# Expert weights split during the last attention rounds, and 71 expert tiles for 72

## The diff under test

The buffers that are last read by the attention's last product (queries, keys, values, probabilities and others) now lie on the right side of SBUF, and the two fp16 weight arrays take their place while the loop still runs. The maxima of the weights go through DRAM to all partitions during the loop. Four parts are loaded at the start of the last round with scores, the others behind all other transfers of SyncE; the splits stand one to a slot in the next two rounds. The routing block keeps the tile table alone, in operations over all experts at once. The number of expert tiles is no longer rounded up to a multiple of 8: 71 for 72.

```diff
@@ attention: SyncE
+                def load_part(n):
+                    e, k = parts[n]
+                    if n == 0:
+                        sp.wait_ge(w_red, 12)
+                    if n >= RB:
+                        sp.wait_ge(part_lo, n - RB + 1)
+                    sp.dma_start(raw[:, n % RB, :].rearrange("p (c f) -> p c f", c=2 if k < 2 else 4), w_src[k][e]).then_inc(part_in[n % RB], 16)
                 def body(b):
+                    if isinstance(b, int) and b == 3:
+                        sp.wait_ge(wm_ready, 2)
+                        sp.dma_start(wm_d.rearrange("(p k) -> p k", k=3), wm[:]).then_inc(wm_out, 16)
+                        sp.wait_ge(wm_out, 16)
+                        sp.dma_start(wm_all[:], wm_d.unsqueeze(0).to_broadcast([P, 3 * P])).then_inc(wm_in, 16)
+                    if isinstance(b, int) and b == B - 1:
+                        for part in range(RB):
+                            load_part(part)
                 iterations(sp, body)
+                for part in range(RB, len(parts)):
+                    load_part(part)
@@ attention: slots of the splits (round, slot)
+        raw = w_raw[:].rearrange("p a (b n) -> p (a b) n", n=1024)
+        part_at = {(B, s): s - 1 for s in range(1, 14)}
+        part_at.update({(B + 1, s): 13 + s for s in range(11)})
@@ attention: ScalarE
+                def split_hi(n):
+                    if n == 0:
+                        act.wait_ge(pv_done, 16 * B)
+                        act.wait_ge(scale_step, SCALE_STEPS)
+                    act.wait_ge(part_in[n % RB], 16 * (n // RB + 1))
+                    k = parts[n][1]
+                    sc.activation(part_of("hi", n), raw[:, n % RB, :], ACT.Copy, scale=R["w_scale"][:, k:k + 1]).then_inc(part_hi, 1)
                 def body(b):
                     for s in range(16):
+                        if isinstance(b, int) and (b, s) in part_at:
+                            split_hi(part_at[b, s])
@@ attention: VectorE
+                def split_lo(n):
+                    dve.wait_ge(part_hi, n + 1)
+                    k = parts[n][1]
+                    ve.scalar_tensor_tensor(out=part_of("lo", n), in0=raw[:, n % RB, :], scalar=R["w_scale"][:, k:k + 1],
+                                            in1=part_of("hi", n), op0=ALU.mult, op1=ALU.subtract).then_inc(part_lo, 1)
                 def body(b):
                     for s in range(16):
+                        if isinstance(b, int) and (b, s) == (2, 15):
+                            partial_max()
+                        if isinstance(b, int) and (b, s) == (B - 2, 0):
+                            scales()
+                        if isinstance(b, int) and (b, s) in part_at:
+                            split_lo(part_at[b, s])
@@ tiles_of
-    n = KE * T // TE + E - 1
-    return -(-n // U) * U
+    return KE * T // TE + E - 1
@@ route: VectorE
-                for n in range(len(parts)):
-                    split_lo(n)
-                    e = n % E
-                    if 0 < n < E:
-                        chain(ve.tensor_tensor(tb[:, e:e + 1], tb[:, e - 1:e], ntile[:, e - 1:e], ALU.add))
...
+                chain(ve.tensor_tensor(pairs[:], earlier[:], ntile[:].unsqueeze(1).to_broadcast([P, E, E]), ALU.mult))
+                chain(ve.reduce_sum(tb[:], pairs[:], AX_X))
+                chain(ve.tensor_tensor(reached[:, :, 1:], iota[:, E:].unsqueeze(2).to_broadcast([P, NTL, E - 1]),
+                                       tb[:, 1:].unsqueeze(1).to_broadcast([P, NTL, E - 1]), ALU.is_ge))
+                chain(ve.tensor_scalar(jump[:], ntile[:], float(-TE), float(RT), ALU.mult, ALU.add))
+                chain(ve.tensor_tensor(moved[:, :, 1:], reached[:, :, 1:], jump[:, 0:E - 1].unsqueeze(1).to_broadcast([P, NTL, E - 1]), ALU.mult))
+                chain(ve.reduce_sum(off_f[:], moved[:, :, 1:], AX_X))
+                chain(ve.scalar_tensor_tensor(out=R["tile_off"][:], in0=iota[:, E:], scalar=float(TE), in1=off_f[:], op0=ALU.mult, op1=ALU.add))
+                chain(ve.reduce_sum(e_f[:], reached[:, :, 1:], AX_X))
                 chain(ve.tensor_scalar(R["tile_e"][:], e_f[:], float(WE), None, ALU.mult))
@@ build
+            W.update(until_last_product(nc, over))
             prepare_weights(nc, W, x, w_qkv, b_qkv, w_out, b_out, gamma, beta, xn2_d, table_d, sum_d, cleared)
+            over.close()
+            for part in ("hi", "lo"):
+                R[part] = weights.enter_context(nc.sbuf_tensor(f"we_{part}", [P, E * WE], F16, side="right"))
+            attention(nc, W, R, x, y_d, x2_d, xn2_d, table_d, sum_d, qk_d, mt_d, wm_d, router, w_src, w_max, (cleared, 16 * clears(T)))
```

More of the change, by code:

```diff
@@ L272, with attention @@
 BANK = {(kind, i): n % NB for n, (_, kind, i, _) in enumerate(USES)}
-def attention(nc, W, x, y_d, x2_d, xn2_d, table_d, sum_d, qk_d, mt_d, router, w_src, w_max, cleared):
+def attention(nc, W, R, x, y_d, x2_d, xn2_d, table_d, sum_d, qk_d, mt_d, wm_d, router, w_src, w_max, cleared):
     B = x.shape[0]
@@ L291, in attention @@
         y = sb("y", [P, 4, 256])
[L292 to L297, removed]
+        z, z_hi, z_lo, qk_hi, qk_lo, probs = (W[n] for n in ("z", "z_hi", "z_lo", "qk_hi", "qk_lo", "probs"))
         mx = sb("mx", [P, 2, 16])
@@ L337, in attention, with part_of @@
         sp_passed, pool_passed, dve_passed = sem("sp_passed"), sem("pool_passed"), sem("dve_passed")
+        wm, wm_all = sb("wm", [P, 3]), sb("wm_all", [P, 3 * P])
+        wm_ready, wm_out, wm_in, scale_step = sem("wm_ready"), sem("wm_out"), sem("wm_in"), sem("scale_step")
+        raw = w_raw[:].rearrange("p a (b n) -> p (a b) n", n=1024)
+        parts = [(e, k) for e in range(E) for k in range(3)]
+        part_in, part_hi, part_lo = [sem(f"part_in{k}") for k in range(RB)], sem("part_hi"), sem("part_lo")
+        part_at = {(B, s): s - 1 for s in range(1, 14)}
+        part_at.update({(B + 1, s): 13 + s for s in range(11)})
+        def part_of(which, n):
+            e, k = parts[n]
+            return R[which][:, e * WE + k * 1024:e * WE + (k + 1) * 1024]
         x_in, xp_in, yp_in = sem("x_in"), sem("xp_in"), sem("yp_in")
@@ L938, in _, with partial_max, scales, chain @@
                 }
+                def partial_max():
+                    dve.wait_ge(w_red, 12)
+                    ve.reduce_max(wm[:], w_max[:].rearrange("p (k n) -> p k n", k=3), AX_X).then_inc(wm_ready, 1)
+                    dve.wait_ge(wm_ready, 1)
+                    ve.tensor_scalar(wm[:], wm[:], 2.0 ** -100, None, ALU.max).then_inc(wm_ready, 1)
+                def scales():
+                    count = [0]
+                    def chain(ins):
+                        count[0] += 1
+                        ins.then_inc(scale_step, 1)
+                        dve.wait_ge(scale_step, count[0])
+                    inv = R["w_scale"]
+                    dve.wait_ge(wm_in, 16)
+                    chain(ve.reduce_max(wm[:], wm_all[:].rearrange("p (n k) -> p k n", k=3), AX_X))
+                    chain(ve.tensor_scalar(wm[:].bitcast(I32), wm[:].bitcast(I32), 23, None, ALU.arith_shift_right))
+                    chain(ve.tensor_scalar(wm[:].bitcast(I32), wm[:].bitcast(I32), 23, None, ALU.logical_shift_left))
+                    chain(ve.reciprocal(inv[:], wm[:]))
+                    chain(ve.tensor_scalar(R["g_scale"][:], wm[:, 0:1], 2.0 ** -13 / XS, None, ALU.mult))
+                    chain(ve.tensor_scalar(R["u_scale"][:], inv[:, 0:1], 2.0 ** -16 / XS, None, ALU.mult))
+                    chain(ve.tensor_scalar(R["y_scale"][:], wm[:, 0:1], wm[:, 1:2], 2.0 ** -10, ALU.mult, ALU.mult))
+                    chain(ve.tensor_scalar(R["y_scale"][:], R["y_scale"][:], wm[:, 2:3], None, ALU.mult))
+                    chain(ve.tensor_tensor(R["y_scale2"][:], R["y_scale"][:], R["y_scale"][:], ALU.mult))
+                    chain(ve.tensor_scalar(inv[:], inv[:], 2.0 ** 13, None, ALU.mult))
+                def split_lo(n):
[3 more added lines that the diff above has]
+                                            in1=part_of("hi", n), op0=ALU.mult, op1=ALU.subtract).then_inc(part_lo, 1)
                 def body(b):
@@ L963, in _, with until_last_product, sb @@
                 iterations(dve, body)
+                dve.wait_ge(part_lo, len(parts))
+def until_last_product(nc, ctx):
+    def sb(name, shape, dt=F32R):
+        return ctx.enter_context(nc.sbuf_tensor(name, shape, dt, side="right"))
+    return {
+        "wq_hi": sb("wq_hi", [P, 2, 768]), "wq_lo": sb("wq_lo", [P, 2, 768]), "v_aug": sb("v_aug", [P, 4, NH, VW], F32),
+        "q_st": sb("q_st", [P, G, SLOTS, 512]), "k_st": sb("k_st", [P, G, SLOTS, 512]),
+        "z": sb("z", [P, 4, 256], F32), "z_hi": sb("z_hi", [P, 2, 512]), "z_lo": sb("z_lo", [P, 2, 512]),
+        "qk_hi": sb("qk_hi", [P, 4, 512]), "qk_lo": sb("qk_lo", [P, 4, 512]), "probs": sb("probs", [P, 2, HG, 512], F32),
+    }
 def shared(nc, ctx):
@@ L987 @@
 WE = 3 * 1024
+SCALE_STEPS = 10
 XS = 1024.0
@@ L998, in tiles_of, with route @@
```

(101 more changed lines are left out.)

6 lines of the change are left out of this document (1 added, 5 removed).

## The program it belongs to

```python
def attn(x):                       # x: 16 batches of 512 rows, 256 wide; 16 heads of 16
    xn = layernorm(x) * gamma + beta
    q, k, v = split_heads(xn @ W_qkv.T + b_qkv)
    ctx = softmax(q @ k.T / sqrt(16)) @ v
    return x + ctx @ W_out.T + b_out

def ffn(x):                        # 8192 rows, 8 experts, hidden width 512, 2 experts a row
    probs = softmax(x @ router)
    w, idx = top_k(probs, 2); w = softmax(w)
    for e in range(8):
        y[e] = (silu(x @ gate[e]) * (x @ up[e])) @ down[e]
    return sum of w * y over the two chosen experts of each row

x = x + layernorm(attn(layernorm(x)))
x = x + layernorm(ffn(layernorm(x)))
```

## Baseline

| | us |
|---|---|
| median of 3 runs | 2162.01 |
| lowest and highest | 2149.11, 2164.16 |
| the profiled execution's own time | 2148.18 |
| its span | 2146.6 |
| PE busy | 1728.2 (81%) |
| DVE busy | 1358.1 (63%) |
| ACT busy | 1049.1 (49%) |
| POOL busy | 867.0 (40%) |

### One profiled run, no edit

How to read it: one execution, slowest core, us unless ns; L and a number is a source line. 1 busy time by engine, 2 the same in 40 slices (tenths; PEclk the granted TensorE clock), 3 DMA queues, 4 the chain that set the end, 5 groups by cost and what they waited for, 6 DMA issues and landing times. The chain is left out here.

```text
span 2146.6 us, 40794 instructions
## 1 busy us (share of the span) xinstructions
PE 1728.2 (81%) x11479; PEld 1081.3 (50%) x11479; DVE 1358.1 (63%) x2849; ACT 1049.1 (49%) x1882; POOL 867.0 (40%) x1107
## 2 busy tenths in 40 slices
PE   2678888888988989998998888301999999999940
PEld 1333344444444444444444443301888888888840
DVE  5567877888888788888788875335333333333328
ACT  1145456556565656655666655123444444444425
POOL 3001111334323324433333333531566666666648
PEclk9588798999899899989889997555999999999975
DMA  5445545445455455454645531136598667666748
GB/s 163 124 115 174 185 118 129 135 116 159 105 138 150 106 135 150 123 140 115 156 107 129 149 96 51 50 100 171 88 169 166 122 102 100 104 98 105 104 81 273
DMA packets 249117, 273.78 MB, mean 128 GB/s; under 512 B 123168, under 2 KB 186784, under 8 KB 248864
## 3 DMA queue, kind: packets, MB, share of 16 engines
q1 hardware_dynamic: 178096, 154.92, 30.4%
q0 software_dynamic: 45424, 87.85, 19.8%
q10 hardware_dynamic: 25472, 29.36, 4.3%
HBM read 138.98 MB, written 114.16 MB: 118 GB/s over the span
## 5 line engine op out<-in xcount | busy, mean ns | idle before, releaser
L774 ACT ACTIVATE a_probs<-stp 128x512 f32<-128x512 f32 x1024 | 573.5, 598 | 513.9 <-PE stp L682 509.8
L954 DVE TENSOR_REDUCE a_mx<-sm 128x1 f32<-128x512 f32 x1024 | 680.4, 683 | 214.2 <-PE sm L674 212.0
L674 PE MATMUL sm<-k_st,q_st 48*128 48x512 f32 x1024 | 473.0, 515 | 119.5 <-DVE a_mx L954 81.9
L682 PE MATMUL stp<-q_st,k_st 50*128 50x512 f32 x1024 | 462.9, 514 | 25.3 <-DMA q_st<-mt_d 22.9
L674 PEld LDWEIGHTS sm<-k_st,q_st 48*128 48x128 f32 x1024 | 189.1, 204 | 490.5 <-DVE a_mx L954 306.9
L652 PE MATMUL cacc<-a_probs,v_aug 128*32 128x512 f32 x2048 | 310.3, 681 | 1.3 <-ACT a_probs L774 1.2
L1356 DVE SCALAR_TENSOR_TENSOR e_h<-ps_u,u_scale,e_sg 128x512 f32<-128x512 f32 x144 | 108.1, 751 | 305.4 <-PE ps_u L1274 305.4
L1244 POOL DMA_INDIRECT sum_d<-e_yw,e_pair x144 | 230.3, 1599 | 172.2 <-ACT e_yw L1330 144.2
L1272 PE MATMUL ps_g<-e_x_t,we_hi 128*128 128x256 f16 x576 | 157.6, 274 | 63.8 <-DMA e_x_t<-e_xg 63.5
L682 PEld LDWEIGHTS stp<-q_st,k_st 50*128 50x128 f32 x1024 | 184.7, 202 | 42.9 <-issue 18.2
L1319 ACT ACTIVATE e_sg<-ps_g,g_scale 128x512 f32<-128x512 f32 x144 | 99.0, 687 | 189.9 <-PE ps_g L1274 186.1
(11 more groups left out here) (206 smaller groups left out, 2996.1 us busy)
## 6 DMA issues: line engine op xcount, KB each, us to landing
qk_d<-a_qk_hi SPq DMA_DIRECT2D x256, 128.0 KB, 2.4
q_st<-qk_d SPq DMA_DIRECT2D x128, 192.0 KB, 3.4
k_st<-qk_d SPq DMA_DIRECT2D x128, 192.0 KB, 4.3
qk_d<-a_qk_lo SPq DMA_DIRECT2D x128, 128.0 KB, 3.9
y_d<-a_y POOLq DMA_DIRECT2D x16, 512.0 KB, 4.7
a_xp<-in_L_attn_hidden_states POOLq DMA_DIRECT2D x16, 512.0 KB, 8.2
a_yp<-y_d POOLq DMA_DIRECT2D x16, 512.0 KB, 9.2
sum_d<-zeros SPq DMA_DIRECT2D x16, 512.0 KB, 4.1
```

What stands on the lines that cost most here:

```text
L674: te.matmul(sm[r % 2][:], q_st[at:at + KR, ga, slot, t * P:(t + 1) * P], k_st[at:at + KR, ga, slot, :], start=True, stop=True).then_inc(sm ...
L682: te.matmul(stp[r % 2][:], k_st[at:at + KM, g, r // 2, j * P:(j + 1) * P], q_st[at:at + KM, g, r // 2, :], start=True, stop=True).then_inc ...
L774: sc.activation(probs[:, j % 2, r, :], stp[r % 2][:], ACT.Exp, scale=HD ** -0.5).then_inc(exp_done, 1)
L954: ve.reduce_max(mx[:, ga % 2, row:row + 1], sm[r % 2][:], AX_X).then_inc(max_done[r % 2], 1)
```

## On the chip

Faster: a run takes 1.5% less time than it did.

The changed kernel takes 2122.93 us, the median of 4 runs (2119.63 to 2131.73), against 2156.59 us before (2149.11 to 2164.16, 4 runs; the 2162.01 above is the median of the first three). The medians lie 34 us apart; the ratio is 0.985 with a 95% interval of 0.981 to 0.989, 1.5% faster. The forecast was 2118 us, in a range of 2098 to 2140.

The account below looks back on a forecast made before the run. It took the stretch from attention to first expert product, paced by loading 24 weight parts, as what the change shortens: -43 - 8 + 10 = -41 us from 2162 gives 2120, stated as 2118 us, range 2098 to 2140.

Parts of the forecast that it names:

- What leaves the stretch between attention and experts: Last attention table entry to first expert product: scale and splits leave, table ready about 1437 instead of 1480, 43 us less.
- The chain of small vector operations: Between attention and first expert product: some 14 small vector operations stay, estimated at 6 us.
- One expert tile less: Expert stage: one tile of 72 products falls away, 7.9 us less, once.
- What the closing rounds give back: Attention's last rounds: splits between the closing chain's steps, only part free, 10 us given back.
- The first seven parts: Attention's last rounds: their splits should fall into an idle time of DVE before 1355.
- The next six: Attention's last rounds: the splits after the first seven were expected to put 7 us on the chain.
- the last eleven: Attention's last rounds: the final splits hide mostly behind GpSimd's table entries, costing 3 us.
- The rival: Closing chain: waits for loaded parts add 46 us, ACT-DVE coupling 10; about 2167 us, 5 slower; no separate chance given.
- The row that showed both engines busy by 5.9 and 5.5 us in 10: Attention's last rounds: DVE and GpSimd take turns, PE nearly idles, so only part is free for splits.

Follow-up runs that it names:

- the changed kernel's second trace: The changed kernel run once more with no edit, for another trace: median 2122.66 us, span of the trace 2112.6 us.

## Looking back

### Why the prediction was right, and which of its steps missed

The kernel became 34 us faster, where the sum of the terms was 41 us, and took 2123 us, where 2118 were forecast. The direction was right and so was the mechanism of the gain; the cost in the closing rounds was too small and is the step that failed. That the time came out within 5 us is in part luck: 2118 is 44 us below the median of 2162 that the forecast started from, a gain 10 us too large, and a fourth run put the median of before at 2156.6.

**What leaves the stretch between attention and experts: forecast 43 us, measured 44 to 45.** The weight scale and the 24 splits were to leave this stretch, and they did. The time from the last table entry of the attention to the first expert product fell from 71.25 to 26.42 and 27.05 us in two traces. This is the main cause of the outcome. The chain of small vector operations that builds the tile table, estimated at 6 us, took 5.1. The 24 splits had needed 46 us there, since each part of 512 KB had to be loaded first, and PE and GpSimd had nothing else to do.

**One expert tile less: forecast 7.9 us, measured 4 to 10.** With 72 tiles put back the expert stage took 7.9 to 9.6 us longer than in three traces of 71 tiles at the same granted clock, and the kernel 9 us, with overlapping runs. But at the other clock that occurred the stage of before, with 72 tiles, took only 3.8 to 7.5 us longer than three stages of 71. The term is right as far as the runs resolve it.

**What the closing rounds give back: forecast 10 us, measured 16 to 17.** This is the step that failed, and it has three parts.

- *The first seven parts were to fall into an idle time of VectorE, for nothing.* They cost 4 to 5 us. VectorE was idle, but the stretch ends with the load of `yp`, the attention's output of the last batch, on GpSimd's queue: it was issued 1.1 us later and landed after 8.9 to 10.1 us instead of 6.0. With the loads of the later parts left out it was issued as late and landed after 7.7 us, so this stretch was still 2.8 us longer than before. The later loads thus have 1.2 to 2.4 us of it and the splits the rest; why the load lands 1.7 us later beside splits alone stays open.
- *The next six were to put 7 us on the chain, the last eleven 3 us, hidden behind GpSimd's table entries.* Between the sum of `yp` and the next batch's first table entry start twelve splits, the last of them 0.6 us before its end, and they cost 9.7 us (33.45 for 23.72); the five behind them cost 1.9. That is 11.6 us for 10. The forecast took a split as time in VectorE's order, on the chain or hidden behind GpSimd. It did not see that a low part also stops GpSimd. With a maximum of nearly the same length (1.21 us for 1.28) in place of each low part, which reads one SBUF tensor and not two, 7.2 of the 9.7 us were gone; the 2.5 that stay are what VectorE's time in its order costs. With the low parts taken out of these rounds, and loads and high parts left in, the stretch was back at 23.73 us. Neither the kind of the operation nor what it writes makes the difference: in the trace of the kernel before, one of the same kind that writes 512 elements and has one of its two inputs in PSUM ran beside GpSimd's sum, and both kept their lengths, 0.75 and 2.39 us. The Trainium skill, in SBUF — State Buffer, section Who interferes with whom, states this as a rule: a VectorE instruction with two SBUF inputs contends with a GpSimd instruction that reads SBUF, and the one that comes second waits for the whole of the first. These traces agree: GpSimd operations of 0.20 us became 1.07 to 1.28 us beside a split of 1.28, and GpSimd's busy time in this stretch rose by 6.7 us.

"Hidden behind GpSimd" was therefore the wrong picture: GpSimd was the engine that the end waited for, and the operation meant to hide behind it delayed it.

**The rival: the in-order waits for each loaded part put all 46 us on the closing chain, and the coupling of ScalarE and VectorE 10 more.** It did not come about. The chain lost 16 to 17 us, and with the later loads and the waits for them left out it still lost 15, so those waits are 1 to 2 us of it.

The row that showed both engines busy by 5.9 and 5.5 us in 10 was read rightly as a chain that goes to and fro, but busy shares do not tell what one engine does to the other; the length of GpSimd's operations beside each kind of vector operation does. The trace of the kernel before had such a case in its closing rounds, a `place` sum of GpSimd of 1.27 us among others of 0.20, at the same time as the vector operation on `xn_s` with two SBUF inputs.

One more finding corrects the idea of the change itself. With all 24 splits put behind the closing rounds, starting when VectorE has no step left of its own, the kernel took 2126.59 us, where the changed kernel beside it took 2122.66, a difference within the spread of the runs. In the traces, from the last exponential to the first expert product, it is 132.9 against 129.2 us, and 157.7 before. So spreading the splits over the rounds is worth about 4 us in these stretches, and the other 25 are there with all that this variant keeps: scale, buffers and the first loads are ready, the splits run while GpSimd writes its last entries and the block ends, and the tile table is built in 14 operations.

### What to carry to other kernels

Before moving vector work beside a chain that runs through GpSimd, look at how many SBUF tensors it reads, and compare the lengths of GpSimd's operations that overlap such an instruction with their neighbours of the same shape: a few long ones among short ones give the price away ahead of the change. Work that goes off an idle stretch brings what the stretch was long, but what it costs in its new place is the delay of the engine that the end waits for, not its own busy time. And where a kernel varies by 10 us from run to run, measure between two events of the changed stretch: here the steadiest stretch repeated to 0.02 us and the least steady to 1.2.

### What the runs showed of the hardware that had not been expected

The blocking goes both ways. In the changed kernel's second trace (timeline, closing rounds) GpSimd's sum of `x` and a split overlap, and both are long: 3.33 us for a sum that took 2.34 before, and 3.28 us for a split of 1.28.

```profile
1368.32 1.28 DVE L1008 SCALAR_TENSOR_TENSOR we_lo<-a_w_raw,w_scale,we_hi 128x1024 f16<-128x1024 f32 x1
1368.47 3.33 POOL L580 TENSOR_TENSOR a_x<-a_xp,a_a 128x1024 f32<-128x1024 f32 x1 [1.55 <-DVE a_a L831]
...
1369.61 3.28 DVE L1008 SCALAR_TENSOR_TENSOR we_lo<-a_w_raw,w_scale,we_hi 128x1024 f16<-128x1024 f32 x1
```

The lengths fit this order: the first split was there ahead of the sum, which waited for it; the second split came behind and waited for the sum. In the kernel with the maximum the same sum took 2.35 us.

GpSimd's indirect DMAs were held up as well. Issuing one table entry takes 0.97 us, the first of a series 1.10; where a split was running when it began it took up to 1.71 in the changed kernel, 1.70 without later loads, and up to 2.08 where the low parts ran back to back. Beside the maximum alone none took over 1.11; the one of 1.79 in that kernel overlaps the operation on `xn_s` with its two inputs. Not every entry was held up: those that had begun just before a split kept their 0.97 (in the changed kernel's second trace one at 1337.93, with a split from 1338.10). Lines of the kernel without later loads, timeline:

```profile
1395.19 1.28 DVE L1006 SCALAR_TENSOR_TENSOR we_lo<-a_w_raw,w_scale,we_hi 128x1024 f16<-128x1024 f32 x1
1395.76 1.70 POOL L531 DMA_INDIRECT table_d<-pay,a_row_i  x1 [0.85 <-POOL pay L503]
```
